# Reduction of a 1024 x 1024 matrix to tridiagonal form: another order of the steps with one to five blocks, products from broadcast vectors, and shared panel ends

## The chip, the cores and the metric

The kernel runs on one core of one Trainium2 chip. Its five engines work from queues of their own: TensorE (PE, with its weight loads as PEld), VectorE (DVE), ScalarE (ACT), GpSimd (POOL) and SyncE (SP, which only starts transfers here). They are ordered by semaphores alone. The metric is the device time of one execution, in microseconds (us).

## The reference

A graph layer works in the eigenvectors of a normalized Laplacian; a second graph layer over the eight batches and two layer normalizations follow. The eigenvectors are what costs time.

```python
def _L0_gnn_ref(features, A, W1, b1, W2, b2):
    deg = jnp.sum(A, axis=0) + jnp.sum(A, axis=1) - jnp.diagonal(A)
    d_inv_sqrt = jnp.where(deg > 0, jax.lax.rsqrt(deg), 0.0)
    L = jnp.diag(deg) - A
    L_norm = d_inv_sqrt[:, None] * L * d_inv_sqrt[None, :]
    _, U = jnp.linalg.eigh(L_norm)
    agg = jnp.einsum('mn,bnd->bmd', U.T, features)
    h = jax.nn.relu(agg @ W1 + b1)
    out = h @ W2 + b2
    return jnp.einsum('nm,bmd->bnd', U, out)
...
x = _layernorm(x + _L0_gnn_ref(x, adj, L0_gnn_W1, L0_gnn_b1, L0_gnn_W2, L0_gnn_b2), axis=-1)
x = _layernorm(x + _L1_gnn_ref(x, L1_gnn_W, adj, L1_gnn_bias), axis=-1)
```

x is 8 x 1024 x 128 and adj is 1024 x 1024, both float32.

## The kernel before

The eigendecomposition has the classical parts: `tridiagonalize` makes the matrix tridiagonal by 1024 Householder steps; eigenvalues and eigenvectors of the tridiagonal matrix follow, then the way back and the layers. The change touches `tridiagonalize` alone.

**Tiling.** A vector of 1024 elements lies as 128 partitions by 8 blocks; the matrix A as eight such blocks of rows. Steps go in blocks of 128 (`kb`), so that n = 8 - `kb` blocks are left ("eight blocks", "five blocks" name these stretches of 128 steps). A block has four panels of 32 steps. Within a panel A isn't changed; its corrections are kept as columns v and w in `VW` and, with the sign turned, in `WVn`. The width w of what is read of them is 16, 32, 48 and 64 in the four quarters of a panel (`SEG` = 8 steps each). At a panel's end `VW` and `WVn` are transposed by TensorE, copied out of PSUM to `VWT` and `WVT`, multiplied, and added to A; A is split anew into three bf16 `parts`.

**One step.** From the current row x and its three bf16 pieces `xe`:

- `split_x` (L221-225, DVE) makes the second and third piece. TensorE multiplies `parts` by `xe` (L417), 3 n² small products, into `av`.
- The sum of squares (ScalarE L359) and the pivot x·unit (GpSimd L468) go as `part` through a product with ones (L402) to all partitions: `al_ps` and `ss_ps`. ScalarE takes the root (L365).
- `panel_products` (DVE L218, L219) and the row at the pivot (GpSimd L472) make `cpart`, and TensorE sums it over partitions (L407, "the correction product") into `c_ps`; `correct` and `sum_correction` (DVE L230, L235) make `corr`.
- From the root DVE makes `half`, `pair`, the shift `sn` (L253), the pivot of v (L257), the second of the pair (L258), the guard against a zero row (L263), the reciprocals `rec` (L267), `r` (L271), `gs` (L286) and `xg` (L289).
- `summed` (L277 or L294), `ax` (L279 or L295) and the dot of v with ax (L144) give `dots`; TensorE sums it to `f_ps` (L425). With seven and eight blocks the dot comes straight from `av`.
- GpSimd makes the column of A (L479), `zc`, `scol`, `u` (L486), the second dot (L489, L492) and `minus_gg` (L494); the columns of `VW` and `WVn` come from ScalarE and GpSimd, a step later.
- `rax` (L298), `y` (L299) and `x` (L302): x = xg·f + y is the next row.

The order on each engine is that of the code. Two constants choose it: with n up to `C_FIRST` = 5 TensorE makes the sums and the correction product ahead of the matrix product; above it between its blocks. With n up to `DOT_LAST` = 6 the dot takes ax. DVE, ScalarE and GpSimd are unrolled, TensorE runs loops. A wait on DVE's own earlier result is written out too (`ch.reach`, `ch.step`), by a counter `dve_done`. An instruction carries one wait; each further wait ahead of it is an instruction of its own in that engine's queue.

## Time and profile before

| | us |
|---|---|
| time, median of 3 runs | 10447.19 |
| lowest and highest | 10445.8, 10449.74 |
| the profiled execution | 10446.82 |
| its span | 10445.0 |
| DVE busy | 7800.0 (75%) |
| PE busy | 5873.8 (56%) |
| POOL busy | 3370.2 (32%) |
| ACT busy | 3157.5 (30%) |
| stretch with 8, 7, 6, 5 blocks | 1250.2, 1094.7, 974.3, 810.5 |
| stretch with 4, 3, 2, 1 blocks | 743.1, 701.8, 665.8, 628.6 |

A stretch is 128 steps and four panel ends, so a step takes between some 8.4 us (eight blocks) and 4.8 us (one block). A busy share of 75% does not make DVE the bound: in a chain of steps each engine idles while others work. What counts is which wait ends last ahead of an instruction, and it differs from stretch to stretch. `us` is a time, `ns` where it is marked so.

### The profile page before, as it was taken

What the parts mean: (1) busy time and instruction counts of PE and PEld (TensorE: products, weight loads), DVE (VectorE), ACT (ScalarE), POOL (GpSimd) and SP (SyncE); (2) the same over time, 40 slices, a digit from 0 to 9 for tenths busy, and PEclk for the clock granted to TensorE, in tenths of its full rate; (3) what the DMA queues carried; (4) which work ended last, traced back from release to release, by engine and by line L of the source; (5) the groups of instructions that cost most, each with busy time, mean ns of one, the idle gap of its engine ahead of it and who ended that gap; (6) DMA issues with size and microseconds to landing.
All of it is one profiled execution on the core that took longest, in us unless ns stands there. A gap on an engine that the chain in (4) does not pass through costs nothing. (4 is left out here: it accounts for less than half of the span.)

```text
span 10445.0 us, 277037 instructions
## 1 busy us (share of the span) xinstructions
PE 5873.8 (56%) x90802; PEld 4965.9 (48%) x90802; DVE 7800.0 (75%) x37370; ACT 3157.5 (30%) x13125; POOL 3370.2 (32%) x13882
## 2 busy tenths in 40 slices
PE   5888888887777777666555554430000001027866
PEld 5777877776666676566555444430000000014433
...
PEclk5555555555555555555555555555555555568988
...
GB/s 22 1 1 1 1 1 1 1 1 1 1 1 1 1 1 1 1 1 1 1 1 1 1 1 1 1 3 1 0 0 0 0 0 0 0 0 10 18 16 16
DMA packets 103591, 30.76 MB, mean 3 GB/s; under 512 B 81587, under 2 KB 99763, under 8 KB 102838
## 3 DMA queue, kind: packets, MB, share of 16 engines
...
## 5 line engine op out<-in xcount | busy, mean ns | idle before, releaser
L417 PEld LDWEIGHTS banks<-xe,parts 128*128 128x128 bf16 x78336 | 2499.7, 107 | 243.9 <-DVE xe L225 202.1
L417 PE MATMUL banks<-xe,parts 128*128 128x3 bf16 x78336 | 2388.9, 167 | 182.1 <-DVE xe L225 166.8
L425 PE MATMUL banks<-dots,ones 128*128 128x1 f32 x2048 | 600.4, 362 | 1292.0 <-DVE dots L144 1292.0
L425 PEld LDWEIGHTS banks<-dots,ones 128*128 128x128 f32 x2048 | 512.8, 311 | 1379.4 <-DVE dots L144 1379.4
L1313 PE MATMUL row<-ident,key 128*128 128x128 f32 x48 | 11.8, 428 | 1526.1 <-DVEq L1239 1526.1
L427 PE MATMUL banks<-dots,ones 128*128 128x1 f32 x2048 | 600.1, 362 | 311.4 <-POOL dots L492 285.1
L1313 PEld LDWEIGHTS row<-ident,key 128*128 128x128 f32 x48 | 9.4, 224 | 1530.7 <-DVEq L1239 1530.7
L407 PE MATMUL banks<-cpart,ones 128*128 128x32 f32 (+3 forms) x2048 | 709.1, 447 | 27.2 <-DVE cpart L219 19.9
L427 PEld LDWEIGHTS banks<-dots,ones 128*128 128x128 f32 x2048 | 512.6, 311 | 399.0 <-POOL dots L492 398.4
L477 POOL TENSOR_TENSOR pivot_sn<-ident,sn 128x1 f32<-128x1 f32 x1024 | 196.1, 191 | 1515.8 <-DVE sn L253 1515.8
L380 ACT ACTIVATE WVn<-u,minus_g 128x8 f32<-128x8 f32 (+7 forms) x1024 | 304.8, 298 | 1174.6 <-POOL u L486 1174.6
L1544 POOL TENSOR_TENSOR B<-B 128x256 f32<-128x256 f32 (+2 forms) x252 | 304.4, 1208 | 1097.5 <-ACT B L1529 1097.5
L402 PE MATMUL banks<-part,ones 128*128 128x2 f32 x2048 | 571.8, 349 | 131.4 <-ACT junk L359 70.4
L402 PEld LDWEIGHTS banks<-part,ones 128*128 128x128 f32 x2048 | 513.7, 311 | 179.3 <-POOL part L468 105.5
L479 POOL TENSOR_TENSOR column<-B,corr 128x8 f32<-128x8 f32 (+7 forms) x1024 | 203.4, 199 | 1223.2 <-DVE corr L235 1223.2
L327 ACT ACTIVATE etab<-sn 128x1 f32<-128x1 f32 x1024 | 207.6, 203 | 1234.8 <-DVE v L257 1234.8
L407 PEld LDWEIGHTS banks<-cpart,ones 128*128 128x128 f32 x2048 | 525.8, 317 | 38.6 <-issue 31.2
L230 DVE TENSOR_TENSOR prod<-VW,banks 128x192 f32<-128x192 f32 (+14 forms) x1024 | 539.0, 526 | 4.1 <-issue 3.1
L235 DVE TENSOR_REDUCE corr<-prod 128x16 f32<-128x256 f32 (+23 forms) x1024 | 534.7, 522 | 0.0
L245 DVE RECIPROCAL rinv<-root 128x1 f32<-128x1 f32 x1024 | 167.0, 163 | 439.5 <-ACT root L365 431.6
L365 ACT ACTIVATE root<-banks,tiny 128x1 f32<-128x1 f32 x1024 | 267.5, 261 | 531.5 <-PE banks L402 531.5
L438 PE MATMUL banks<-WVT,VWT 64*128 64x512 f32 (+3 forms) x496 | 355.6, 887 | 50.3 <-ACT WVT L327 42.4
...
## 6 DMA issues: line engine op xcount, KB each, us to landing
...
```

The costliest lines, as they stand in the source:

```text
L230: TT(prod2[:, B, :, 0:w], VW[:, B, 0:w].rearrange("p b (o n) -> p b o n", o=1).to_broadcast([P, n, 2, w]), c_ps[:, 0:2 * w].rearrange("p ( ...
L235: V.tensor_reduce(corr[:, B, :], prod2[:, B, :, 0:w], AX, ALU.add).then_inc(corr_ready, 1)
L327: return nc.scalar.activation(out, in_, ACT.Copy, scale=scale)
L365: nc.scalar.activation(root[:, :], ss_ps, ACT.Sqrt, bias=tiny[:, 0:1]).then_inc(root_ready, 1)
L380: nc.scalar.activation(minus_gucol(B, s, i), u[:, B], ACT.Identity, scale=minus_g[:, 0:1]).then_inc(gu_ready, 1)
L402: nc.tensor.matmul(banks[:, 4, 0:2], ones[:, :], part[:, :], start=True, stop=True).then_inc(sum_ready, 1)
L407: nc.tensor.matmul(c_ps[:, 0:2 * w], ones[:, :], cpart[:, :, 0:w], start=True, stop=True).then_inc(c_ready, 1)
L417: last = nc.tensor.matmul(av[:, bo, 0:SPLIT], parts[:, k, bi, bo * P:(bo + 1) * P], xe[:, bi, :], start=(k == 0 and bi == kb), stop=(k == ...
L425: nc.tensor.matmul(f_ps, ones[:, :], dots[:, :], start=True, stop=True).then_inc(f_ready, 1)
L427: nc.tensor.matmul(s2_ps, ones[:, :], dots2[:, :], start=True, stop=True).then_inc(s2_ready, 1)
L438: nc.tensor.matmul(psU[:, c % 2, 0:hi - lo], VWT[:, (b - kb) * P:(b - kb + 1) * P], WVT[:, lo - kb * P:hi - kb * P], start=True, stop=True ...
L1544: TT(group(SIDE, k), group(BIG, k), group(NEAR, k), ALU.mult).then_inc(side, 1)
```

## The change

- x lies as a column of a new tile `WVX`, ahead of `WVn`, with a column `units` before it, and DVE's own results x, y, gs and xg get semaphores of their own (`x_new`, `y_ready`, `gs_ready`, `xg_ready`, and `begun_x` for the first piece).
- All steps: gs comes from `rec` and `half` right behind the reciprocals, beside r; the pivot row on GpSimd moves ahead of the wait for x.
- Two to five blocks: DVE makes `part` and the sum of squares itself; GpSimd splits x; `correct` comes ahead of the shift, and guard, reciprocals, gs and r follow the dot.
- Seven and eight blocks: GpSimd makes the second dot from two halves, and `u` after it.
- One block: one product of broadcast x with `WVX` gives both sums and the first correction; a product of the broadcast `units` gives the second; DVE stores w; ScalarE's root comes ahead of the last step's `minus_2a`.
- Panel ends: DVE copies `WVT` while ScalarE copies `VWT`; GpSimd clears `VW` and `WVn`.

```diff
-                                if n <= C_FIRST:
+                                def scale_of_f():
+                                    dve.wait_ge(below_ready, t + 1)
+                                    dve.wait_ge(gs_ready, t + 1)
+                                    TS(xg[:, B], minus_below[:, B], gs[:, 0:1], -4.0, ALU.mult, ALU.mult).then_inc(xg_ready, 1)
+
+                                def scalars():
+                                    dve.wait_ge(rec_ready, t + 1)
+                                    TS(gs[:, :], rec[:, 0:1], g, half[:, 0:1], ALU.mult, ALU.mult).then_inc(gs_ready, 1)
+                                    return ch.done(TS(r[:, :], rec[:, 0:1], half[:, 0:1], 4.0, ALU.mult, ALU.mult))
...
+                                elif n <= C_FIRST:
+                                    TT(part[:, 0:1], x[:, kb:kb + 1], unit, ALU.mult).then_inc(pivot_ready, 1)
+                                    rows_sum(x[:, B], x[:, B], part[:, 1:2], junk2[:, B]).then_inc(norm_ready, 1)
                                     panel_products()
-                                    split_x()
+                                    has_pair = from_root()
+                                    correct()
+                                    shift_of(has_pair)
+                                    sum_correction()
+                                    has_summed = sum_av()
+                                    pivot_of_v()
+                                    ch.reach(has_summed)
+                                    dve.wait_ge(corr_ready, t + 1)
+                                    finish_ax()
+                                    has_pair = second_of_pair()
+                                    dot_ax()
+                                    guard_pair(has_pair)
+                                    reciprocals()
+                                    has_r = scalars()
+                                    scale_of_f()
...
+                                dve.wait_ge(xg_ready, t + 1)
+                                dve.wait_ge(y_ready, t + 1)
                                 dve.wait_ge(f_ready, t + 1)
                                 STT(out=x[:, B], in0=xg[:, B], scalar=f_ps, in1=y[:, B], op0=ALU.mult, op1=ALU.add).then_inc(x_new, 1)
-                                ch.step(STT(out=xe[:, B, 0], in0=xg[:, B], scalar=f_ps, in1=y[:, B], op0=ALU.mult, op1=ALU.add))
+                                STT(out=xe[:, B, 0], in0=xg[:, B], scalar=f_ps, in1=y[:, B], op0=ALU.mult, op1=ALU.add).then_inc(begun_x, 1)
...
-                        V.memset(VW[:, :, :], 0.0).then_inc(cleared, 1)
-                        V.memset(WVn[:, :, :], 0.0).then_inc(cleared, 1)
+                        for lo, hi in halves[kb]:
+                            V.tensor_copy(WVT[:, lo:hi], psT2[:, lo:hi]).then_inc(turned_out, 1)
...
+                                nc.tensor.matmul(c_ps[:, 0:w + 2], x[:, kb:kb + 1].to_broadcast([P, P]), WVX[:, 0:w + 2, kb], start=True, stop=True).then_inc(sum_ready, 1)
+                                if i:
+                                    second_sum(t - 1)
...
+                                nc.tensor.matmul(row_ps[:, 0:w], units[:, kb:kb + 1].to_broadcast([P, P]), WVn[:, 0:w, kb], start=True, stop=True).then_inc(c_ready, 1)
...
+                                if t:
+                                    pool.wait_ge(c_ready, t)
+                                if n <= DIRECT:
+                                    G.tensor_tensor(units[:, kb:kb + 1], ident[:, j:j + 1], ident[:, j:j + 1], ALU.mult).then_inc(unit_ready, 1)
...
+                                else:
+                                    pool.wait_ge(begun_x, t + 1)
+                                    G.tensor_tensor(x_rest[:, B], x[:, B], xe[:, B, 0], ALU.subtract).then_inc(first_x, 1)
+                                    G.tensor_tensor(xe[:, B, 1], x[:, B], xe[:, B, 0], ALU.subtract).then_inc(second_x, 1)
+                                    pool.wait_ge(first_x, small + 1)
+                                    pool.wait_ge(second_x, small + 1)
+                                    G.tensor_tensor(xe[:, B, 2], x_rest[:, B], xe[:, B, 1], ALU.subtract).then_inc(x_ready, 1)
...
+                        G.memset(VW[:, :, :], 0.0).then_inc(cleared, 1)
+                        G.memset(WVn[:, :, :], 0.0).then_inc(cleared, 1)
```

**The order on DVE, five blocks, from the guard to x.** Lines are those of each kernel's own file. Of the waits in brackets the last is the one that the instruction carries; those before it are instructions of their own. Before:

```order
L263 TENSOR_SCALAR pair<-pair,zero 128x2 [waits dve_done,zero_ready]
L267 RECIPROCAL rec<-pair 128x2 [waits g_ready]
L271 TENSOR_SCALAR r<-rec,half 128x1 [waits rec_ready]
L277 TENSOR_REDUCE summed<-banks 128x5 [waits av_ready,v_body,v_ready]
L279 TENSOR_TENSOR ax<-summed,corr 128x5 [waits corr_ready,dve_done]
L144 ISA junk,dots<-v,ax 128x5 [waits ax_ready]
L144 ISA dots 128x1
L286 SCALAR_TENSOR_TENSOR gs<-rec,r 128x1 [waits dve_done]
L289 TENSOR_SCALAR xg<-minus_below,gs 128x5 [waits dve_done,below_ready]
L298 SCALAR_TENSOR_TENSOR rax<-ax,r,zc 128x5 [waits column_ready]
L299 TENSOR_TENSOR y<-rax,nmask 128x5 [waits dve_done]
L302 SCALAR_TENSOR_TENSOR x<-xg,banks,y 128x5 [waits f_ready,dve_done]
```

After, from `summed`:

```order
L267 TENSOR_REDUCE summed<-banks 128x5 [waits av_ready]
L296 SCALAR_TENSOR_TENSOR v<-ident,sn,WVX 128x1 [waits sn_ready]
L270 TENSOR_TENSOR ax<-summed,corr 128x5 [waits corr_ready,dve_done]
L299 SCALAR_TENSOR_TENSOR pair<-sn,banks 128x1
L152 ISA junk,dots<-v,ax 128x5 [waits ax_ready,v_body,v_ready]
L152 ISA dots 128x1
L304 TENSOR_SCALAR pair<-pair,zero 128x2 [waits dve_done,zero_ready]
L308 RECIPROCAL rec<-pair 128x2 [waits g_ready]
L317 TENSOR_SCALAR gs<-rec,half 128x1 [waits rec_ready]
L318 TENSOR_SCALAR r<-rec,half 128x1
L313 TENSOR_SCALAR xg<-minus_below,gs 128x5 [waits gs_ready,below_ready]
L324 SCALAR_TENSOR_TENSOR rax<-ax,r,zc 128x5 [waits column_ready,ax_ready,dve_done]
```

The guard, `rec` and r stood ahead of `summed`; now guard, `rec`, gs and r stand behind the dot, and gs ahead of r.

**The order on DVE, eight blocks, from `ax` to the split of the next x.** Before:

```order
L295 TENSOR_TENSOR ax<-summed,corr 128x8 [waits dve_done]
L298 SCALAR_TENSOR_TENSOR rax<-ax,r,zc 128x8 [waits column_ready,ax_ready]
L299 TENSOR_TENSOR y<-rax,nmask 128x8 [waits dve_done]
L302 SCALAR_TENSOR_TENSOR x<-xg,banks,y 128x8 [waits f_ready,dve_done]
L303 SCALAR_TENSOR_TENSOR xe<-xg,banks,y 128x8
L223 TENSOR_TENSOR x_rest<-x,xe 128x8 [waits x_new,dve_done]
```

After:

```order
L270 TENSOR_TENSOR ax<-summed,corr 128x8 [waits dve_done]
L324 SCALAR_TENSOR_TENSOR rax<-ax,r,zc 128x8 [waits column_ready,ax_ready,dve_done]
L328 TENSOR_TENSOR y<-rax,nmask 128x8 [waits dve_done]
L403 SCALAR_TENSOR_TENSOR WVX<-xg,banks,y 128x8 [waits f_ready,y_ready,xg_ready]
L404 SCALAR_TENSOR_TENSOR xe<-xg,banks,y 128x8
L232 TENSOR_TENSOR x_rest<-WVX,xe 128x8 [waits begun_x,x_new]
```

The instructions are the same, and what they carry differs: `rax` carried `ax_ready`, `x` and `x_rest` carried `dve_done` (of y and of `xe`); now these waits (`ax_ready`, `y_ready`, `begun_x`) are separate.

**The order on GpSimd, one block, from the end of one step to `u` of the next.** Before:

```order
L492 TENSOR_TENSOR dots<-pivot_u,dots 128x1 [waits dots_ready,pivot_u_ready]
L494 TENSOR_TENSOR minus_gg<-rec,minus_g 128x1 [waits tabled]
L468 TENSOR_TENSOR part<-x,ident 128x1 [waits x_new]
L472 TENSOR_TENSOR cpart<-WVn,ident 128x32 [waits gu_ready,v_stored]
L473 TENSOR_TENSOR minus_below<-x,nmask 128x1
L450 TENSOR_TENSOR av_twice<-VW,minus_2a 128x1 [waits a_ready,v_stored]
L453 TENSOR_TENSOR VW<-av_twice,WVn 128x1 [waits twice_ready,gu_ready]
L477 TENSOR_TENSOR pivot_sn<-ident,sn 128x1 [waits sn_ready]
L479 TENSOR_TENSOR column<-B,corr 128x1 [waits corr_ready]
L482 TENSOR_TENSOR zc<-column,zero 128x1 [waits zero_ready,column_ready]
L483 TENSOR_TENSOR scol<-column,sn 128x1
L486 TENSOR_TENSOR u<-scol,ax 128x1 [waits ax_ready,column_ready]
```

After:

```order
L657 TENSOR_TENSOR dots<-pivot_u,dots 128x1 [waits dots_ready,pivot_u_ready]
L659 TENSOR_TENSOR minus_gg<-rec,minus_g 128x1 [waits tabled]
L608 TENSOR_TENSOR WVX<-ident 128x1 [waits c_ready]
L626 TENSOR_TENSOR minus_below<-WVX,nmask 128x1 [waits x_new]
L630 TENSOR_TENSOR pivot_sn<-ident,sn 128x1 [waits sn_ready]
L632 TENSOR_TENSOR column<-B,corr 128x1 [waits corr_ready]
L635 TENSOR_TENSOR zc<-column,zero 128x1 [waits zero_ready,column_ready]
L636 TENSOR_TENSOR scol<-column,sn 128x1
L651 TENSOR_TENSOR u<-scol,ax 128x1 [waits ax_ready,column_ready]
```

`part`, the pivot row and the two instructions that stored w have gone; `units` (L608, into `WVX`) stands behind `minus_gg`.

## Rows read from the trace of the kernel before

**Rows 1.** The page's part 2: granted clock in 40 slices of the span.

```profile
PEclk5555555555555555555555555555555555568988
```

**Rows 2.** Windows: eight blocks and what follows; busy us and instructions by engine, clock.

```profile
114.50:1364.70 1250.20, 1078.32 (x25811) 969.67 (x25811) 913.53 (x4042) 345.73 (x1553) 348.93 (x1663) 0.51 0.01 1
...
6983.50:10445.00 3461.50, 944.28 (x3146) 538.51 (x3146) 2250.82 (x7295) 782.35 (x1351) 749.13 (x568) 0.62 0.02 5
```

**Rows 3.** Groups of DVE, eight blocks: busy us, mean ns, idle before, releaser.

```profile
L144 DVE CUSTOM_DVE_ANT_1 junk<-banks,v,partial 128x24 f32<-128x24 f32 x127 | 30.8, 243 | 110.5 <-PE banks L417 110.5
...
L302 DVE SCALAR_TENSOR_TENSOR x<-xg,banks,y 128x8 f32<-128x8 f32 x128 | 29.5, 231 | 4.5
L263 DVE TENSOR_SCALAR pair<-pair,zero 128x2 f32<-128x2 f32 x128 | 29.3, 229 | 14.5 <-DVE pair L258 0.9
```

**Rows 4.** Timeline of DVE, one step with five blocks; start, duration, idle before.

```profile
3660.16 0.22 DVE L263 TENSOR_SCALAR pair<-pair,zero 128x2 f32<-128x2 f32 x1
3660.41 0.17 DVE L267 RECIPROCAL rec<-pair 128x2 f32<-128x2 f32 x1
3660.61 0.21 DVE L271 TENSOR_SCALAR r<-rec,half 128x1 f32<-128x1 f32 x1
3661.02 0.17 DVE L277 TENSOR_REDUCE summed<-banks 128x5 f32<-128x15 f32 x1 [0.20 <-PE banks L417]
3661.23 0.17 DVE L279 TENSOR_TENSOR ax<-summed,corr 128x5 f32<-128x5 f32 x1
3661.43 0.17 DVE L144 CUSTOM_DVE_ANT_0 junk<-v,ax 128x5 f32<-128x5 f32 x1
...
3661.78 0.23 DVE L289 TENSOR_SCALAR xg<-minus_below,gs 128x5 f32<-128x5 f32 x1
3661.92 0.22 DVE L298 SCALAR_TENSOR_TENSOR rax<-ax,r,zc 128x5 f32<-128x5 f32 x1
3662.17 0.18 DVE L299 TENSOR_TENSOR y<-rax,nmask 128x5 f32<-128x5 f32 x1
3662.39 0.23 DVE L302 SCALAR_TENSOR_TENSOR x<-xg,banks,y 128x5 f32<-128x5 f32 x1
```

**Rows 5.** TensorE in that step, and all of GpSimd's minus_below.

```profile
3658.30 0.61 PE L407 MATMUL banks<-cpart,ones 128*128 128x32 f32 x2
3658.72 2.17 PE L417 MATMUL banks<-xe,parts 128*128 128x3 bf16 x75
...
L473 POOL TENSOR_TENSOR minus_below<-x,nmask x1024: 183/198/732, 86.5 to 6979.2; 128x8 f32<-128x8 f32 x22, 128x5 f32<-128x5 f32 x22, 128x2 f32<-128x2 f32 x22, 128x7 f32<-128x7 f32 x21
```

**Rows 6.** Timeline of DVE, one step with two blocks: root's reciprocal and x.

```profile
5954.72 0.16 DVE L245 RECIPROCAL rinv<-root 128x1 f32<-128x1 f32 x1 [0.31 <-ACT root L365]
...
5958.09 0.23 DVE L302 SCALAR_TENSOR_TENSOR x<-xg,banks,y 128x2 f32<-128x2 f32 x1
```

**Rows 7.** Timeline of one step with one block: TensorE, then GpSimd.

```profile
6572.70 0.56 PE L402 MATMUL banks<-part,ones 128*128 128x2 f32 x2
6573.14 0.69 PE L407 MATMUL banks<-cpart,ones 128*128 128x64 f32 x2
...
6575.92 0.19 POOL L486 TENSOR_TENSOR u<-scol,ax 128x1 f32<-128x1 f32 x1 [0.38 <-DVE ax L279]
...
6576.67 0.19 POOL L494 TENSOR_TENSOR minus_gg<-rec,minus_g 128x1 f32<-128x1 f32 x1
```

**Rows 8.** A panel end: ScalarE, DVE; DVE's memsets; a GpSimd row of like size.

```profile
385.98 1.07 ACT L327 ACTIVATE VWT<-banks 64x512 f32<-64x512 f32 x2 [6.84 <-PE banks L432]
386.95 1.07 ACT L327 ACTIVATE WVT<-banks 64x512 f32<-64x512 f32 x2
...
389.30 1.48 DVE L174 TENSOR_TENSOR B<-B,banks 128x512 f32<-128x512 f32 x2 [2.09 <-PE banks L438]
...
L312 DVE MEMSET WVn<- x32: 485/485/485, 386.7 to 6987.1; 128x512 f32 x32
...
L1544 POOL TENSOR_TENSOR B<-B 128x512 f32<-128x512 f32 x56 | 71.0, 1268 | 177.9 <-ACT B L1529 177.9
```

343 lines of the change are left out of this document (225 added, 118 removed).

## The prediction

> **What bounds the kernel now.** I read the page's clock row first, then busy time by stretch, then one step of the tridiagonalization engine by engine. TensorE is granted half its clock all through it, the 1.2 GHz level [rows 1], so the clock is not what the change moves. The tridiagonalization runs from 114.5 to 6983.5 us; the 3461.5 us behind it run code that the diff leaves alone [rows 2]. What counts is 1024 dependent steps, from one x to the next.
>
> No engine is full in a step; a loop through all five is. With eight blocks DVE idles for the matrix product 110.5 us in 127 steps (.87 a step) [rows 3]: there the path is x, its split, TensorE, dots, ax, rax, y, x. With five blocks, one step reads: TensorE's correction product starts at 3658.30, its matrix product at 3658.72, DVE's idle wait for it ends at 3661.02 after .20 us, and from there DVE's own instructions run to the end of x at 3662.62 [rows 4, 5]. The guard, the reciprocal and r (3660.16 to 3660.82) lie ahead of that wait, in time that would otherwise be idle. With two blocks no wait for the product is left in front of DVE: its instructions are the path from root to x [rows 6].
>
> **The price of a wait.** An instruction carries one wait; each further one is an instruction of its own. What starts right behind an instruction on which it depends shows a gap of 4.5 us in 128 if it carries that wait (.035 us; x), and 14.5 in 128 where the late one is the separate one (.113; the guard, which carries its wait for zero) [rows 3]. So a late wait that loses its carried place costs .078. The order shows three such places in every step with six to eight blocks: the split of x (waits for xe, carries x_new), rax (ax separate, r carried) and x (y separate, xg carried). With two to five it is two: the dot (ax) and x (y).
>
> The Trainium skill, page "VectorE: DVE Perf Modes", section "The DRAIN you can't avoid", says that a semaphore after each DVE operation costs nothing extra; if that held for the extra wait too, the first rival below would come true, while the rows say .078 for each.
>
> **Eight, seven and six blocks.** All three places lie on the path: 3 x .078 = .23. What goes with gs (it no longer follows r, nor xg the dot chain) was hidden in the wait for the product. Eight: .23 x 128 = +30. Seven: the same in the first half, .16 in the second, where DVE reaches the product late and gs without its wait gives back .07: +25. Six: summed now carries its wait for the product (-.08) and xg follows the dot directly, but gs stands ahead of summed, and the dot's wait for ax is separate. In the first quarter DVE has idle time for it, +.03; then I take .19, .27, .27 by the same count: 32 x .76 = +24. Bounds for the three together: 0 (the waits run into the idle time) and +120 (.078 at four places of all 384 steps). The split of pivot_u on GpSimd feeds only s2, which isn't waited for in these steps: 0.
>
> **Five blocks.** Here the new order costs most. From the start of summed the old order runs 1.60 to the end of x [rows 4], and its separate wait puts .12 more before it: 1.72. The new order from the same event, by distances between starts in the same rows: carried wait .02; summed to ax .21 (v between them is covered); to dot .28 (.20 and a separate wait); read .09; guard .07; guard to reciprocal .25; to gs .20; gs to xg .32 (its own .21 and a separate wait); rax .14; to x .47 + .08; x .23. Sum 2.36, +.64. Every one of guard, reciprocal and scalars was ahead of the product's wait before and is behind it now, and no other engine is late there: f needs the dot and one small product, .6 us. The product itself comes a little later, since DVE makes part and the norm (.22 of issue) ahead of the panel product and so of TensorE's correction product, which stands in front of the matrix product in its queue [rows 5]; the split of x that went to GpSimd is not what TensorE waits for. I take +.05 to +.1: together .75. In the last quarter the old order is itself limited by DVE (its product and reduction grow with w), and I take .45. 32 x (.7 + .75 + .75 + .45) = +85. Bounds +50 and +110.
>
> **Four, three and two blocks.** With two blocks and w = 48 the old path from the root's reciprocal to x is 5954.72 to 5958.09 = 3.37 [rows 6]. New: five scalar instructions .46, the product .35 + .04, reduction .25, summed and v .20, dot .27, guard .16, reciprocal .26, gs .20, xg .32, rax .14, y .25, x .29 (the distances are those of the walk above): 3.19, -.18. Sn, the second of the pair and the hand-over after each small product now fill gaps of other instructions. The root comes .07 sooner, as DVE makes both sums itself, but the panel product a little later: I take -.21 there, and by the same walk -.27, -.22, -.21, -.08 for the four widths: -25. Four blocks lie between: the product's wait still ends later than DVE's own chain in the narrow widths, so +.30, +.22, +.15, +.13 = +26; three: -.24, -.21, -.10, +.06 = -16. Bounds for the three: -70 and +50.
>
> **One block.** Before, part, its sum (.56) and root [rows 7]. Now one product makes both sums and the correction: its like with 64 columns is .69, and the two-column one .56 to .60. But it needs GpSimd's units, which stands behind u, pivot_u, dots2 and minus_gg; u to minus_gg is .75 between starts in the profile [rows 7], and the column ahead of them waits for the second row product, which DVE now makes after the dot. By spacing units ends some .4 after x, and the root is .25 later than before. Less -.07 in the rest: +.13 to +.22, +24. A weight load of a broadcast x has no like in the trace. Its nearest row is the plain load and product: 0 to +.3 a step (+38).
>
> **Panel ends.** TensorE's update waits for both copies on ScalarE, 385.98 and 386.95 to 388.02; with WVT copied on DVE beside VWT it can start .97 earlier [rows 8]. 16 ends with two chunks x .97 and 16 smaller ones of .1 to .5: -21. The memsets go to GpSimd, .485 each on DVE [rows 8]. Its nearest row is a two-input 128x512 of 1.268: two of these take 2.5 of the 2.3 us that pass before DVE's first update is ready, +.3 x 32 = +10 at worst by that row, 0 by DVE's. At twice that row, +80; I take 0.
>
> **Sum:** 30 + 25 + 24 + 85 + 26 - 16 - 25 + 24 - 21 = +152. The profiled execution took 10446.8 us, the median 10447.2; they are the same here. Forecast 10600.
>
> **Rivals.**
> (A) The other side: an added wait costs nothing. The forecast holds 3 x 256, 3 x 128 and 2 x 640 = 2432 late separate waits, 190 us. Without them 10600 - 190 = 10410, faster. It decides once such a wait costs less than .016. For it: the order alone does not show which of the waits is the late one. Against: the guard shows .113 on the mean of 128 steps [rows 3].
> (B) GpSimd's new work is slow: the memsets at 2.5 us each (+80 as above), or the broadcast product at its upper bound (+38). 10640 to 10720. For it: GpSimd's two-input row is 2.6 times DVE's memset of the same shape [rows 8]. Against: a memset reads nothing.
> (C) The x split on GpSimd is held up by DVE's panel product. minus_below runs .198 at the median and .732 at most [rows 5], and that product stands beside it. The split's three operations end about 1.1 us after x, the correction product at 1.6; one operation held for .53 is still hidden, two put the matrix product .5 late in the widest quarter of two to five blocks: 128 x .5 = +64, 10665. It decides from .5 us of delay. Against: the product is that long only with w = 64.
> The Trainium skill, "GPSIMD Engine Reference", section "Specifications", says that GpSimd's memory interfaces are shared with VectorE and contend with DVE instructions that have two SBUF inputs, as that product does; by that all three operations would be held, which is (C) with 1.1 us in place of .5.
> (D) Gains cancel losses: five blocks lose only .3 a step (+38) because the product is late enough to hide the chain, and the waits cost half: 10447 + 152 - 47 - 95 = 10457.
>
> **How the numbers follow.** Forecast .80 (10540 to 10650), B and C .09, A .06, D .05. The range takes the bounds of the blocks' terms, B's lower part and C: 10530 to 10690. A measurement tells about .2% (21 us) from no change. Faster .07, within .2% .03, slower .90.
>
> **What would show it.** Each step right: with eight blocks gaps of .11 at the split, rax and x, and a step .2 longer; with five, idle time at summed grown to .8 or so, guard to r behind the dot, and a step of 5.9 instead of 5.2; with two, a step of about 4.6 instead of 4.8; panel ends 1 us shorter. Wrong: if gaps stay .035 (A), if TensorE's matrix product waits for x_ready (C), if the first update at a panel end waits for cleared (B), or if the new five-block step is no longer because something else had been late.

## The result and the profile after

| | before | after |
|---|---|---|
| time, median, us | 10447.99 | 10591.60 |
| lowest and highest | 10445.8, 10449.74 | 10584.87, 10608.12 |
| ratio, 95% interval | | 1.014 [1.0122, 1.0157] |
| the profiled execution | 10446.82 | 10584.87 |
| DVE, ACT, POOL busy | 7800.0, 3157.5, 3370.2 | 7661.1, 2921.5, 3601.6 |

The kernel is 1.4% slower, 144 us; the forecast was 10600 within 10530 to 10690. The profiled execution of the changed kernel is the shortest of its four, 138 us above before's. DVE and ScalarE are busy for less time than before and the kernel is slower: busy time was not what set the end.

The windows of the changed kernel, one line for each stretch from eight blocks to one (columns as in [rows 2]: from and to, length, busy us of the five engines, clock):

```profile
114.90:1355.20 1240.30, 1068.43 (x25812) 961.91 (x25813) 902.82 (x4041) 328.40 (x1545) 405.33 (x1929) 0.52 0.01 1
1355.20:2442.70 1087.50, 899.32 (x20027) 811.27 (x20027) 843.33 (x4015) 309.33 (x1529) 396.40 (x1928) 0.51 0.01 1
2442.70:3451.00 1008.30, 741.61 (x15007) 669.08 (x15007) 764.16 (x3738) 306.46 (x1510) 336.76 (x1674) 0.51 0.01 1
3451.00:4347.20 896.20, 621.59 (x10757) 558.67 (x10757) 672.90 (x3713) 257.53 (x1240) 382.96 (x1928) 0.50 0.01 1
4347.20:5114.60 767.40, 502.17 (x7243) 449.19 (x7243) 614.35 (x3637) 241.21 (x1188) 377.95 (x1928) 0.51 0.01 1
5114.60:5806.70 692.10, 417.52 (x4537) 371.98 (x4537) 557.30 (x3625) 232.80 (x1181) 368.27 (x1928) 0.50 0.01 1
5806.70:6457.00 650.30, 348.10 (x2597) 313.03 (x2597) 512.62 (x3613) 225.95 (x1171) 360.10 (x1923) 0.50 0.01 1
6457.00:7138.40 681.40, 281.65 (x1415) 250.01 (x1415) 472.39 (x3696) 207.26 (x1025) 221.59 (x1277) 0.50 0.00 1
```

Against before (1250.2, 1094.7, 974.3, 810.5, 743.1, 701.8, 665.8, 628.6 us) the stretches changed by -9.9, -7.2, +34.0, +85.7, +24.3, -9.7, -15.5 and +52.8 us, +154.5 together. The clock is at the same level. Taking each stretch apart by the distance between the ends of consecutive x updates gives this; "steps" is what lies within panels, summed over the stretch, the forecast is beside it, and the last two columns are medians of one step:

| blocks | forecast, steps | measured, steps | step at w = 16, 32, 48, 64: before | after |
|---|---|---|---|---|
| 8 | +30 | +1.0 | 8.38 8.43 8.48 8.58 | 8.36 8.43 8.51 8.60 |
| 7 | +25 | -3.1 | 7.22 7.24 7.48 7.94 | 7.14 7.23 7.48 7.99 |
| 6 | +24 | +38.6 | 6.39 6.50 6.78 7.21 | 6.50 6.77 7.21 7.64 |
| 5 | +85 | +86.4 | 5.21 5.37 5.60 6.12 | 5.91 6.13 6.35 6.61 |
| 4 | +26 | +26.9 | 4.85 5.12 5.38 5.70 | 5.21 5.33 5.55 5.85 |
| 3 | -16 | -7.5 | 4.81 4.97 5.17 5.37 | 4.64 4.84 5.08 5.44 |
| 2 | -25 | -12.7 | 4.77 4.83 4.97 5.10 | 4.59 4.70 4.83 5.03 |
| 1 | +24 | +55.0 | 4.76 4.76 4.79 4.82 | 5.13 5.19 5.26 5.32 |
| panel ends | -21 | -30.0 | | |

The rest of the span, which the diff does not touch, was 16.8 us shorter (3444.7 against 3461.5). Two windows of it, before and after, over the same work: the column ahead of the last two is the granted clock.

```profile
9483.50:9583.50 100.00, 70.89 (x292) 48.15 (x291) 32.65 (x128) 4.10 (x4) 0.00 (x0) 0.83 0.00 1
```

```profile
9638.40:9738.40 100.00, 66.94 (x294) 40.35 (x295) 33.29 (x121) 6.14 (x6) 0.00 (x0) 1.00 0.00 1
```

The granted clock is 1.00 here, the 2.4 GHz level throughout, where the mean was .83 before. The code of this part is the same in every kernel of this document, and over their traces it took between 3444.7 us (the changed kernel's, the shortest) and 3468.5 us, while medians of unchanged steps repeat within .03 us or so. So the difference of 16.8 us is not put down to the change, and the experiments are read by stretches and steps where that decides.

**Five blocks**, a step with w = 16, timeline of DVE in the changed kernel from `summed` on:

```profile
3703.24 0.17 DVE L267 TENSOR_REDUCE summed<-banks 128x5 f32<-128x15 f32 x1 [1.04 <-PE banks L512]
...
3703.45 0.15 DVE L270 TENSOR_TENSOR ax<-summed,corr 128x5 f32<-128x5 f32 x1
...
3703.78 0.18 DVE L152 CUSTOM_DVE_ANT_0 junk<-v,ax 128x5 f32<-128x5 f32 x1
...
3703.94 0.23 DVE L304 TENSOR_SCALAR pair<-pair,zero 128x2 f32<-128x2 f32 x1
3704.20 0.17 DVE L308 RECIPROCAL rec<-pair 128x2 f32<-128x2 f32 x1
3704.40 0.27 DVE L317 TENSOR_SCALAR gs<-rec,half 128x1 f32<-128x1 f32 x1
3704.59 0.20 DVE L318 TENSOR_SCALAR r<-rec,half 128x1 f32<-128x1 f32 x1
3704.78 0.23 DVE L313 TENSOR_SCALAR xg<-minus_below,gs 128x5 f32<-128x5 f32 x1
3704.92 0.22 DVE L324 SCALAR_TENSOR_TENSOR rax<-ax,r,zc 128x5 f32<-128x5 f32 x1
3705.17 0.16 DVE L328 TENSOR_TENSOR y<-rax,nmask 128x5 f32<-128x5 f32 x1
3705.43 0.23 DVE L403 SCALAR_TENSOR_TENSOR WVX<-xg,banks,y 128x5 f32<-128x5 f32 x1
```

From the start of `summed` to the end of x are 2.42 us (3703.24 to 3705.66) where [rows 4] had 1.60, and the idle time ahead of `summed` has grown from .20 to 1.04 us. The guard (3703.94) stands behind the dot. gs takes .27, not .21.

**Eight blocks**, groups of DVE in that stretch of the changed kernel (columns as in [rows 3]):

```profile
L152 DVE CUSTOM_DVE_ANT_1 junk<-banks,v,partial 128x24 f32<-128x24 f32 x127 | 30.8, 243 | 124.3 <-PE banks L512 124.2
...
L403 DVE SCALAR_TENSOR_TENSOR WVX<-xg,banks,y 128x8 f32<-128x8 f32 x128 | 29.5, 230 | 12.3 <-DVE y L328 0.9
...
L324 DVE SCALAR_TENSOR_TENSOR rax<-ax,r,zc 128x8 f32<-128x8 f32 x128 | 28.9, 226 | 11.6
...
L232 DVE TENSOR_TENSOR x_rest<-WVX,xe 128x8 f32<-128x8 f32 x127 | 21.2, 167 | 13.0
```

The gaps ahead of x, rax and the split are 12.3, 11.6 and 13.0 us in 128 (.09 to .10 each), where a carried wait shows .035; the forecast had .11. Yet the steps are no longer than before (+.03 at most), and DVE idles for the matrix product 124.3 us in place of 110.5.

### The profile page after: what moved, and what is told of

Its sections match the earlier page's. It is cut to its first block and busy times, and to the rows that moved or that the text cites. A ratio compares the mean times of both kernels' runs of the same rounds, so it can differ in the third digit from the quotient of the medians.

```text
span 10583.1 us, 277348 instructions
## 1 busy us (share of the span) xinstructions
PE 5818.6 (55%) x90802; PEld 4922.0 (47%) x90802; DVE 7661.1 (72%) x37482; ACT 2921.5 (28%) x11797; POOL 3601.6 (34%) x15098
## 3 DMA queue, kind: packets, MB, share of 16 engines
HBM read 17.31 MB, written 6.64 MB: 2 GB/s over the span
## 5 line engine op out<-in xcount | busy, mean ns | idle before, releaser
L518 PE MATMUL banks<-dots,ones 128*128 128x1 f32 x2048 | 600.4, 362 | 955.6 <-DVE dots L152 955.6
L518 PEld LDWEIGHTS banks<-dots,ones 128*128 128x128 f32 x2048 | 512.9, 311 | 1051.2 <-DVE dots L152 1051.2
L545 PE MATMUL banks<-part,ones 128*128 128x2 f32 x1792 | 500.7, 349 | 404.2 <-DVE part L152 403.5
L507 PE MATMUL banks<-dots,ones 128*128 128x1 f32 x2048 | 594.9, 360 | 215.4 <-POOL dots L657 126.1
L1714 POOL TENSOR_TENSOR B<-B 128x256 f32<-128x256 f32 (+2 forms) x252 | 303.8, 1206 | 1097.5 <-ACT B L1699 1097.5
L545 PEld LDWEIGHTS banks<-part,ones 128*128 128x128 f32 x1792 | 449.3, 311 | 444.0 <-DVE part L353 442.8
L507 PEld LDWEIGHTS banks<-dots,ones 128*128 128x128 f32 x2048 | 518.7, 314 | 291.6 <-POOL dots L657 171.9
L550 PE MATMUL banks<-cpart,ones 128*128 128x64 f32 (+3 forms) x1792 | 619.2, 447 | 35.8 <-DVE cpart L241 27.9
L491 ACT ACTIVATE WVX<-u,minus_g 128x8 f32<-128x8 f32 (+7 forms) x1024 | 304.7, 298 | 997.0 <-POOL u L648 741.5
L246 DVE TENSOR_TENSOR prod<-VW,banks 128x512 f32<-128x512 f32 (+17 forms) x896 | 506.8, 566 | 32.6 <-PE banks L550 22.2
L251 DVE TENSOR_REDUCE corr<-prod 128x16 f32<-128x512 f32 (+24 forms) x896 | 510.0, 569 | 0.5 <-issue 0.2
L550 PEld LDWEIGHTS banks<-cpart,ones 128*128 128x128 f32 x1792 | 454.8, 314 | 50.3 <-issue 43.7
L1716 POOL TENSOR_TENSOR B<-B 128x256 f32<-128x256 f32 (+2 forms) x252 | 369.2, 1465 | 19.8
```

Of the source, the lines that this page charges most:

```text
L246: TT(prod2[:, B, :, 0:w], VW[:, B, 0:w].rearrange("p b (o n) -> p b o n", o=1).to_broadcast([P, n, 2, w]), c_ps[:, 0:2 * w].rearrange("p ( ...
L251: V.tensor_reduce(corr[:, B, :], prod2[:, B, :, 0:w], AX, ALU.add).then_inc(corr_ready, 1)
L491: nc.scalar.activation(minus_gucol(B, s, i), u[:, B], ACT.Identity, scale=minus_g[:, 0:1]).then_inc(gu_ready, 1)
L507: nc.tensor.matmul(s2_ps, ones[:, :], dots2[:, :], start=True, stop=True).then_inc(s2_ready, 1)
L518: nc.tensor.matmul(f_ps, ones[:, :], dots[:, :], start=True, stop=True).then_inc(f_ready, 1)
L545: nc.tensor.matmul(banks[:, 4, 0:2], ones[:, :], part[:, :], start=True, stop=True).then_inc(sum_ready, 1)
```

## The experiments

Each kernel is the changed one with a short edit, unless it says otherwise.

### The second dot (e1)

```diff
-                                if n > DOT_LAST:
+                                if False:
                                     pool.wait_ge(pivot_sn_ready, t + 1)
```

This is GpSimd's branch; the other branch makes `u` first.

> The changed kernel with one part undone: with seven and eight blocks GpSimd again makes u first and then the second dot from it, as before the change. Theory: the steps with eight and seven blocks stayed as long as before, although DVE's gaps at the split, rax and x grew, because the second dot now comes earlier and TensorE's product of it (s2), which stands in its queue ahead of the next matrix product, no longer holds that up. Undone, these steps grow by .15 to .25 us, the 256 of them by 40 to 60 us, and the wait ahead of the matrix product ends with s2 again. Rival: s2 was never late and the grown gaps lie in other idle time; then the steps stay within .03 us of 8.36, 8.43, 8.51, 8.60 and 7.14, 7.23, 7.48, 7.99. Steps with six blocks and fewer are untouched by either.

Measured: 10619.56 us in one execution. Steps with eight blocks 8.46, 8.52, 8.58, 8.65 (+.10, +.10, +.07, +.05 against the changed kernel), with seven 7.28, 7.33, 7.49, 7.99 (+.14, +.10, +.01, 0); +20 us within these panels, half of the least that was expected, in the right place.

TensorE's timeline at the start of one such step with w = 48, before, changed, and undone (x ended at 578.20, 576.42 and 601.33):

```profile
578.48 0.59 PE L427 MATMUL banks<-dots,ones 128*128 128x1 f32 x2 [0.65 <-POOL dots L492]
579.11 0.24 PE L417 MATMUL banks<-xe,parts 128*128 128x3 bf16 x3
```

```profile
576.21 0.59 PE L507 MATMUL banks<-dots,ones 128*128 128x1 f32 x2 [0.28 <-POOL dots L647]
577.24 0.21 PE L512 MATMUL banks<-xe,parts 128*128 128x3 bf16 x2 [0.44 <-DVE xe L234]
```

```profile
601.58 0.58 PE L507 MATMUL banks<-dots,ones 128*128 128x1 f32 x2 [0.74 <-POOL dots L657]
602.21 0.34 PE L512 MATMUL banks<-xe,parts 128*128 128x3 bf16 x7
```

Before, the product of the second dot (s2, L427) starts .28 after x and the matrix product (L417) stands behind it until .91. In the changed kernel s2 (L507) is over .38 after x and the matrix product starts at .82, when x is split. Undone, s2 starts at .25 again and the matrix product at .88.

So two chains lead from ax to the next matrix product: rax, y, x and its split on DVE, and u, the second dot and s2 on GpSimd and TensorE. Before, the second ended last. By the medians with eight blocks and w = 16, the end of x comes .73 after the end of ax before and .84 in the changed kernel (the separate waits of rax and x), and the matrix product starts .90 after x before and .77 in the changed kernel. The sums are 1.63 and 1.61: what the late waits cost, the earlier second dot gives back. That is why the steps did not move.

In e1 the chain through s2 ends last again, so none of the three late waits costs anything there. The +.09 that e1 shows over before lies in that chain itself: s2 starts 1.00 after the end of ax before and 1.09 in e1. GpSimd's u, before and in e1:

```profile
L486 POOL TENSOR_TENSOR u<-scol,ax 128x8 f32<-128x8 f32 x128 | 25.8, 201 | 207.4 <-DVE ax L295 207.4
```

```profile
L651 POOL TENSOR_TENSOR u<-scol,ax 128x8 f32<-128x8 f32 x128 | 30.5, 238 | 199.1 <-DVE ax L270 199.1
```

The second dot (L492, L657) takes .213 in place of .191 too. Why both are slower in e1 is not shown.

### Carried waits (e2)

The same instructions; only which wait is written first, and so carried, changes. Four of the seven places (the others are the shift, rax and the split of x):

```diff
                                 def dot_ax():
+                                    dve.wait_ge(ax_ready, t + 1)
                                     dve.wait_ge(v_ready, t + 1)
                                     if n > 1:
                                         dve.wait_ge(v_body, t + 1)
-                                    dve.wait_ge(ax_ready, t + 1)
...
+                                    ch.reach(has)
                                     dve.wait_ge(zero_ready, t + 1)
-                                    ch.reach(has)
...
+                                    dve.wait_ge(gs_ready, t + 1)
                                     dve.wait_ge(below_ready, t + 1)
-                                    dve.wait_ge(gs_ready, t + 1)
...
+                                dve.wait_ge(y_ready, t + 1)
                                 dve.wait_ge(xg_ready, t + 1)
-                                dve.wait_ge(y_ready, t + 1)
                                 dve.wait_ge(f_ready, t + 1)
```

> The changed kernel with the same instructions and the same waits, but each of DVE's instructions carries the wait that ends last (y for x, ax for rax and for the dot, xe for the split, gs for xg, the pair for sn and for the guard), and the others are separate. Theory: a late separate wait costs .06 us on DVE wherever DVE's chain is the path. Eight, seven and six blocks: three places, -.18 a step (-70 us in all); five to two blocks: dot, xg and x, -.18 a step (-92); one block: five places, up to -.3 (-38). Together -150 to -200 us, about 10420. Rival: another product in TensorE's queue (s2, or f) is late at once, and less than a third is got back: -20 to -60 us.

Measured: 10408.82 us, ratio to before .9958 [.9941, .9975]: 183 us less than the changed kernel, and faster than before. Within panels the stretches gained 20, 26, 40, 21, 22, 21, 21 and 18 us against the changed kernel. Groups of DVE with eight blocks:

```profile
L327 DVE SCALAR_TENSOR_TENSOR rax<-ax,r,zc 128x8 f32<-128x8 f32 x128 | 31.9, 249 | 4.5
...
L408 DVE SCALAR_TENSOR_TENSOR WVX<-xg,banks,y 128x8 f32<-128x8 f32 x128 | 29.6, 231 | 5.1 <-DVE y L331 0.7
...
L231 DVE TENSOR_TENSOR x_rest<-WVX,xe 128x8 f32<-128x8 f32 x127 | 21.2, 167 | 4.4
```

The gaps are back at .035 to .04, .055 to .07 less at each of the three places, while rax itself takes .249 in place of .226. With eight blocks a step is .16, .17, .20 and .10 shorter in the four widths. This is the largest effect of one edit in the study, and it comes from the order of lines that look interchangeable. Not all of it undoes the change: the guard's and xg's late waits were there before too (a gap of 14.5 us in 128 steps ahead of each with eight blocks), so e2 ends below before.

The forecast's rival A (an added wait is free) falls with it. The Trainium skill, page "VectorE: DVE Perf Modes", section "The DRAIN you can't avoid", says of eight copies in a row that a semaphore after each costs nothing extra. By these runs a second, separate wait that ends last costs some .06 on DVE; behind the result that a carried one waits for, the gap is .035.

### The pivot row (e3)

```diff
                                     G.tensor_tensor(part[:, 0:1], x[:, kb:kb + 1], ident[:, j:j + 1], ALU.mult).then_inc(pivot_ready, 1)
+                                    if n > C_FIRST:
+                                        pivot_row()
```

and not ahead of the wait for x there.

> The changed kernel with one part undone: with six to eight blocks GpSimd makes the pivot row after x and part, as before, not ahead of the wait for x. Theory: with six blocks and w of 32 and more that row runs beside DVE's update of x and stretches it (.35 us where it takes .23 with other blocks). Undone, x takes .23 again and the steps with six blocks and w = 32, 48, 64 are .12 us shorter, 12 us in all; with eight and seven blocks, where the row ends up behind x anyway, nothing moves. Rival: x is long there for another reason (it is released by TensorE's f there); then it stays .35 and nothing moves.

Measured: 10585.38 us in one execution; steps with six blocks 6.51, 6.77, 7.20, 7.63, as in the changed kernel. x with six blocks, changed and e3:

```profile
L403 DVE SCALAR_TENSOR_TENSOR WVX<-xg,banks,y 128x6 f32<-128x6 f32 x128 | 36.4, 285 | 31.5 <-PE banks L518 31.0
```

```profile
L403 DVE SCALAR_TENSOR_TENSOR WVX<-xg,banks,y 128x6 f32<-128x6 f32 x128 | 29.4, 230 | 31.5 <-PE banks L518 31.0
```

The cause of the stretch was right (.285 on the mean to .230), the gain was not there: with w = 64 the row now runs beside the second instruction of the split, which takes .30 in place of .16, and the matrix product starts .90 after x and not .78. The collision moved to the next instruction in the same chain. What these rows do say is what bounds x with six blocks: 31.0 of the 31.5 us of idle time end with TensorE's f (L518), which follows the dot. So what stands ahead of the dot counts: e2, which shortens the waits there, took 40 us from this stretch, and gs, moved behind the dot in e8, another 10. Seven blocks gained .05 at w = 48 and .06 at w = 64.

### The guard ahead of the product's wait (e4)

```diff
+                                    if n > 3:
+                                        pivot_of_v()
+                                        guard_pair(second_of_pair())
+                                        reciprocals()
+                                        has_r = scalars()
+                                        has_summed = sum_av()
+                                        ch.reach(has_summed)
+                                        dve.wait_ge(corr_ready, t + 1)
+                                        finish_ax()
+                                        dot_ax()
```

> The changed kernel with the guard, the reciprocals, gs and r back ahead of the wait for the matrix product with five and four blocks, and nothing else undone there. Theory: this order alone makes the loss with five blocks. Steps with five blocks go back to within .15 us of the kernel before (5.2 to 5.35 at w = 16, from 5.91), -75 to -95 us in that stretch, and with four blocks to 4.9 to 5.8, -20 to -35 us. Rival: the product comes late by the new order of DVE's first instructions, or by GpSimd's split of x; then under half comes back and idle time at summed shrinks by less than .3 us.

Measured: 10624.41 us, ratio 1.0162 [1.0145, 1.0179]; slower than the changed kernel. Steps with five blocks 5.36, 5.73, 6.32, 6.90: at w = 16 .55 of the .70 came back, at w = 64 another .29 was lost, -20 us in all where -75 to -95 was expected. With four blocks all widths lost (5.29, 5.55, 5.99, 6.48), +44 us. DVE's `summed` in the changed kernel, with five and four blocks, and before with four:

```profile
L267 DVE TENSOR_REDUCE summed<-banks 128x5 f32<-128x15 f32 x128 | 22.2, 173 | 86.2 <-PE banks L512 86.2
...
L267 DVE TENSOR_REDUCE summed<-banks 128x4 f32<-128x12 f32 x128 | 21.5, 168 | 21.6 <-PE banks L512 19.9
```

```profile
L277 DVE TENSOR_REDUCE summed<-banks 128x4 f32<-128x12 f32 x128 | 20.4, 159 | 0.2 <-issue 0.2
```

In e4 this idle time is 0 in both stretches, and yet only a part of the time came back with five blocks and none with four: with the chain ahead of it, `summed` starts later than the product allows. The theory holds only in the narrow steps with five blocks. DVE with five blocks at w = 64 in e4, and what TensorE does with the dot:

```profile
3829.51 0.82 DVE L251 TENSOR_REDUCE corr<-prod 128x10 f32<-128x640 f32 x1
...
3830.70 0.25 DVE L304 TENSOR_SCALAR pair<-pair,zero 128x2 f32<-128x2 f32 x1
...
3831.49 0.16 DVE L267 TENSOR_REDUCE summed<-banks 128x5 f32<-128x15 f32 x1
...
3833.00 0.31 DVE L414 SCALAR_TENSOR_TENSOR WVX<-xg,banks,y 128x5 f32<-128x5 f32 x1 [0.26 <-PE banks L529]
```

```profile
3832.28 0.58 PE L529 MATMUL banks<-dots,ones 128*128 128x1 f32 x2 [1.75 <-DVE dots L152]
```

From the reduction (3829.51) to `summed` 1.98 us pass, 1.06 in the changed kernel; the chain of guard, reciprocal and scalars fills them. Behind `summed`, x then waits .26 for f (L529) and takes .31 beside GpSimd's row. In the changed kernel that chain runs while f is made. Both orders hide something: before `summed` the chain hides behind the matrix product, behind the dot it hides f. The first was worth more with five blocks and w = 16 and 32, the second at w = 64 and with four blocks.

### DVE's order as before with five and four blocks (e7)

```diff
+                                elif 3 < n <= C_FIRST:
...
+                                    shift_of(from_root())
+                                    correct()
+                                    pivot_of_v()
+                                    has_pair = second_of_pair()
+                                    sum_correction()
+                                    guard_pair(has_pair)
+                                    reciprocals()
+                                    has_r = only_r()
+                                    has_summed = sum_av()
```

`only_r` and `only_gs` are the two halves of `scalars`; gs stands behind the dot.

> The changed kernel with DVE's order from the root on as before the change with five and four blocks (shift, correction product, v and the second of the pair, reduction, guard, reciprocals, r, then summed, ax, dot, gs, xg); part and the norm stay on DVE and the split of x on GpSimd. Theory: the loss with five and four blocks is all in that order, and putting the guard first alone did not get it back in wide steps because it left the correction ahead of the shift, with every gap of the chain open. Steps with five blocks 5.3, 5.45, 5.7, 6.2 us (within .15 of before), with four 4.9, 5.1, 5.4, 5.75: -80 us and -25 us. Rival: in wide steps the loss is from DVE's extra first instructions (part and norm); then w = 64 stays above 6.4 and 5.85.

Measured: 10564.78 us in one execution; five blocks 5.40, 5.63, 5.97, 6.46 (-46 us), four 5.22, 5.48, 5.75, 6.03 (+18 us). Against e4, w = 64 gained .44 and .45. Two things differ there, the place of the correction and that of gs, which e7 puts behind the dot; together they were a good part of e4's loss, and they were not taken apart. But +.19 to +.37 over before is left with five blocks and an even +.35 with four, and at w = 64 the steps stayed above both marks set for the rival (6.4, 5.85): the order is not all of it. The carried waits are .11 to .21 a step of the rest, by e2; DVE's first instructions are not, with five blocks, by e10 below. What remains at w = 48 and 64 (+.15 and +.22 in the combination) was not taken apart and stays open. With four blocks both e4 and e7 put the order back and both are slower than the changed kernel, while e2's waits alone took back 22 of the 27 us; what the order costs there by itself is not shown.

### One block: its code taken out (e5), and one instruction moved (e9)

```diff
-        DIRECT = 1
+        DIRECT = 0
```

> The changed kernel with the special code for one block taken out: the last 128 steps run the code of two to five blocks. Theory: the one-block code loses because the root comes .45 us later than before (TensorE's first product waits for GpSimd's units and for a separate wait). Without it the steps with one block are like those with two, or shorter: 4.5 to 4.9 us in place of 5.13 to 5.32, 60 to 80 us less in that stretch; no other stretch moves. Rival: the late part is DVE's own chain there (two row products, the store of w); then the steps with one block lose under .2 us, 25 us.

```diff
+                                if n <= DIRECT and (j + 1) % PW:
+                                    pool.wait_ge(c_ready, t + 1)
+                                    G.tensor_tensor(units[:, kb:kb + 1], ident[:, j + 1:j + 2], ident[:, j + 1:j + 2], ALU.mult).then_inc(unit_ready, 1)
                                 pool.wait_ge(corr_ready, t + 1)
                                 G.tensor_tensor(column
```

> The changed kernel with one instruction moved: with one block GpSimd makes the units of the next step ahead of column, not behind minus_gg at the step's end. Theory: units is what TensorE's first product waits for, so it starts .1 to .25 us sooner after x and the steps with one block are that much shorter (-15 to -30 us). Rival: the separate waits on TensorE or x itself set that start; then it moves by less than .05 and nothing else does.

Measured: e5 10533.83 us, steps 4.52, 4.55, 4.60, 4.69 (-76 us in them); e9 10532.96 us, steps 4.50, 4.57, 4.62, 4.68 (-79 us). One moved instruction gave .63 a step, over twice the upper end of what was expected, and as much as taking the code out. GpSimd, TensorE and ScalarE at the start of a step in the changed kernel (x ended at 6697.36), then e9 (at 6676.12):

```profile
6697.65 0.19 POOL L608 TENSOR_TENSOR WVX<-ident 128x1 f32<-128x1 f32 x1
```

```profile
6698.16 0.64 PE L528 MATMUL banks<-WVX 128*128 128x34 f32 x2 [1.71 <-POOL WVX L608]
```

```profile
6698.90 0.26 ACT L471 ACTIVATE root<-banks,tiny 128x1 f32<-128x1 f32 x1 [1.61 <-PE banks L528]
```

```profile
6676.29 0.64 PE L528 MATMUL banks<-WVX 128*128 128x34 f32 x2 [1.08 <-DVE WVX L403]
```

```profile
6677.03 0.26 ACT L471 ACTIVATE root<-banks,tiny 128x1 f32<-128x1 f32 x1 [0.97 <-PE banks L528]
```

The units end .48 after x and the product starts .32 later, .80 after x; released by x itself it starts at .17. The root follows at 1.54 and .91 (before: 1.07). So with the units early the one-block steps are .14 to .26 shorter than before. The code for two to five blocks, which e5 runs there, does as well, so the special products brought nothing of their own in these runs; and e2 shows that late waits cost another .11 to .17 a step in them.

The .32 is not the price of waiting for four things. The wait for the units is written first, and behind it TensorE's queue holds three small instructions, for registers and for the other waits, which run at 6697.87, 6697.97 and 6698.07, ahead of the load at 6698.16. The wait for x is written last, and the same product starts .17 after x when that ends last. Before, GpSimd's part released its product (L402, two waits) after .20. So here the wait that ends last was cheaper written last, the reverse of DVE; no run tried it for the units.

### Panel ends alone (e6)

The kernel before, with only this part:

```diff
-                        V.memset(VW[:, :, :], 0.0).then_inc(cleared, 1)
-                        V.memset(WVn[:, :, :], 0.0).then_inc(cleared, 1)
+                        for lo, hi in halves[kb]:
+                            V.tensor_copy(WVT[:, lo:hi], psT2[:, lo:hi]).then_inc(turned_out, 1)
...
+                        G.memset(VW[:, :, :], 0.0).then_inc(cleared, 1)
+                        G.memset(WVn[:, :, :], 0.0).then_inc(cleared, 1)
```

> The kernel before with only the panel ends changed (DVE copies WVT beside ScalarE's VWT, GpSimd clears VW and WVn). Expected: panel ends 20 to 30 us shorter in all, by about 1 us each with eight to five blocks and less after, and no step inside a panel moves. Rival: part of the 30 us that the changed kernel's panel ends gained comes from the other edits (the first step of a panel); then this gives 10 to 15 us only.

Measured: 10431.6 us in one execution, beside 10446.33 for before. Panel ends -24.7 us, of it 9.1, 5.4, 3.3 and 1.0 with eight to five blocks, so 2.3 for each of the first four and not 1; no median of a step moved by more than .01, though the sum of all steps came out 8.1 us longer, by single steps that last up to .3 more. The changed kernel's other 5 us are within what the sum varies by (-23 to -32 in the other runs with the same panel ends).

### The kernel before with two waits exchanged (e12)

```diff
-                                dve.wait_ge(zero_ready, t + 1)
                                 ch.reach(has_pair)
+                                dve.wait_ge(zero_ready, t + 1)
...
-                                dve.wait_ge(below_ready, t + 1)
                                 ch.reach(has_gs)
+                                dve.wait_ge(below_ready, t + 1)
```

> The kernel before, with only the place of two waits changed: the guard carries its wait for the pair and xg its wait for gs, and zero and minus_below are waited for separately; no instruction moves. Theory: each is .06 to .08 us sooner. With four blocks and fewer both lie on the path, -.13 to -.16 a step (-65 to -80 us); with five and six blocks only part of it, -.03 to -.08 (-10 to -20); with seven and eight both lie in idle time. About 10360. Rival: a separate wait costs nothing where the waited result is DVE's own (the .113 was the guard's own start); then within 20 us of before.

Measured: 10420.41 us, ratio .9975 [.9966, .9984]: 28 us less, where some 90 were expected. The gain came with seven blocks (-10 us, where none was expected: .15 and .16 a step at w = 48 and 64, as much as both waits) and with six (-11 us); with five to two there was none, with one -5 us. xg and x with three blocks, before and in e12:

```profile
L289 DVE TENSOR_SCALAR xg<-minus_below,gs 128x3 f32<-128x3 f32 x128 | 29.2, 228 | 14.1 <-DVE gs L286 0.5
...
L302 DVE SCALAR_TENSOR_TENSOR x<-xg,banks,y 128x3 f32<-128x3 f32 x128 | 29.0, 227 | 4.9 <-DVE y L299 0.4
```

```profile
L289 DVE TENSOR_SCALAR xg<-minus_below,gs 128x3 f32<-128x3 f32 x128 | 29.2, 228 | 4.8 <-DVE gs L286 0.2
...
L302 DVE SCALAR_TENSOR_TENSOR x<-xg,banks,y 128x3 f32<-128x3 f32 x128 | 29.1, 227 | 12.2 <-DVE y L299 0.4
```

The guard had nothing to give: with five blocks and fewer DVE reduces the correction between the pair and the guard, and the gaps ahead of the guard were under .4 us in 128 steps before. xg's gap fell by .07 a step, and x's rose by .06: x now waits for f, whose separate wait is over .045 ahead of x, where it was over .08 ahead of it before. That leaves x some .035 sooner after ax. The rest went in the next step. What ended TensorE's idle time ahead of the product of part (us, times), before and in e12:

```profile
L402 PE MATMUL banks<-part,ones x2048: 240/352/354, 107.7 to 6979.4; 128*128 128x2 f32 x187
...
  POOL part L468: 105.5, 600
```

```profile
L402 PE MATMUL banks<-part,ones x2048: 238/352/354, 108.0 to 6951.8; 128*128 128x2 f32 x187
...
  POOL part L468: 7.5, 30
```

Before, it waited for part 600 times; in e12 30 times, because s2 stands ahead of it in TensorE's queue. s2 hangs on GpSimd's chain (u, pivot_u, dots2), which starts at ax. That chain did not get shorter but .05 longer (1.05 from the end of ax to s2 in place of 1.00), as pivot_u takes .234 in place of .191, which is not explained. Relative to the end of x, s2 starts at -.135 in place of -.22, the product of part at .54 in place of .48 and the root .07 later. So before the change these steps had three chains of nearly equal length: DVE's own, the one through f and the one through s2. The changed order, with the guard behind the dot, puts the dot and u earlier relative to x (s2 starts 1.03 to .67 ahead of the end of x with five to two blocks), s2 is over in time, and there e2's waits gave .1 to .2 a step.

### The combination (e8), and the beginning of a step (e10)

e8: the changed kernel with the waits of e2, e7's order with five blocks alone, the units of e9, and with six blocks

```diff
-                                    has_r = scalars()
+                                    has_r = scalars() if n > DOT_LAST else only_r()
...
                                         dot_ax()
+                                        only_gs()
                                         scale_of_f()
```

> What the runs pointed to, together: the changed kernel with the late waits carried, gs behind the dot with six blocks, with five blocks DVE's order from the root on as before the change, and the units of one block made ahead of column. By sums over the stretches: the carried waits gave -177 us inside the steps; five blocks from 5.70, 5.96, 6.22, 6.50 to 5.2, 5.45, 5.8, 6.3 (-50); six blocks -.06 to -.15 (-13); one block -.6 (-75). From 10409 to about 10270; 1.7% below the kernel before. Rival: once the waits are carried, f or s2 is late in these steps and half of it is lost, 10340.

Measured: 10276.79 us (10270.81 to 10283.34), ratio to before .9837 [.9824, .9850]; 1.6% faster than before, 315 us below the changed kernel. Steps with six blocks 6.37, 6.41, 6.64, 7.08; five 5.18, 5.43, 5.75, 6.34; four 5.01, 5.16, 5.38, 5.74; two 4.36, 4.53, 4.70, 4.92; one 4.38, 4.41, 4.45, 4.51. Against e2 that is -51 us with five blocks, -81 with one and -10 with six, close to the -50, -75 and -13 expected. With six blocks gs behind the dot costs .11 at w = 16 and gains .23 at w = 48 and 64.

```diff
+        OWN = 4
...
                                 elif n == C_FIRST:
-                                    TT(part[:, 0:1], x[:, kb:kb + 1], unit, ALU.mult).then_inc(pivot_ready, 1)
-                                    rows_sum(x[:, B], x[:, B], part[:, 1:2], junk2[:, B]).then_inc(norm_ready, 1)
                                     panel_products()
+                                    dve.wait_ge(begun_x, t + 1)
+                                    split_x()
```

> The kernel of the combination with one more part undone: with five blocks DVE splits x itself behind the panel product and ScalarE and GpSimd make norm and pivot, as before the change. It tells what the new beginning of a five-block step costs by itself. Theory: DVE's part, norm and its read ahead of the panel product put the correction product, and the matrix product behind it, .05 to .1 later; undone, the steps with five blocks are .05 to .15 shorter at w = 16 and 32 (5 to 15 us) and about even at w = 64, where DVE's chain saves the split. Rival: the new beginning is a gain throughout, and the steps grow by .1 to .2.

Measured: 10275.81 us, ratio .9838 [.9823, .9853], the same as e8. Steps with five blocks 5.22, 5.42, 5.87, 6.32 against 5.18, 5.43, 5.75, 6.34: +3 us in the stretch's steps. Neither theory nor rival holds: over the stretch it makes little difference who splits x and makes part and norm. At w = 48 alone the new beginning gains .12; why there is not shown.

## Why the prediction was right in its sum, and where its steps failed

The total came out within 9 us of the median (10600 against 10591.6), and the sum over the tridiagonalization at +152 against +154.5. That closeness is in good part luck. Of the nine terms three came out right in size, four were off in size and two were wrong: eight and seven blocks came 29 and 28 us lower than forecast and the panel ends 9 lower, against 15, 9, 12 and 31 us higher with six, three, two and one. And the part behind, which the sum held unchanged, was 16.8 us shorter in the trace.

- **Five blocks, +85: right (+86.4).** The walk from `summed` to x gave 2.36 with the carried wait and was 2.42 from start to end. Idle time at `summed` grew as said. The matrix product did not come .05 to .1 later: it started .04 sooner after x at w = 16 and .03 later in the other widths. e4 confirms the order as the cause at w = 16 (.55 of .70), and e7 and e2 give back 46 and 21 us of the stretch. At w = 64 the order alone does not explain it: there the place of the correction or of gs, and f, count too, which the prediction took as one lump (.45, measured .49).
- **Four blocks, +26: right in number (+26.9), the cause not shown.** Idle time at `summed` grew from .2 to 21.6 us, as the step "the product's wait still ends later than DVE's own chain in the narrow widths" has it. But the old order put back made these steps slower still (e4 +44, e7 +18 us), and late waits alone account for 22 of the 27 us (e2). How much of the term is the order's stays open, and the near number owes something to luck.
- **The price of a late separate wait, .078: right where it was read, mis-sized elsewhere.** The guard's gap with eight blocks fell from 14.5 to 4.6 us in e12, .077 a step. At the split, rax and x it is .055 to .07, by the gaps with and without (e2). e2's 183 us, spread over the 3300 or so places that its expectation counted (three in each step with two to eight blocks, five with one), are .055 for each; places differ, as one block gave .15 for its five and six blocks .24 to .34. The sum held 190 us for 2432 places.
- **Eight and seven blocks, +30 and +25: wrong (+1.0, -3.1).** The step that failed is "The split of pivot_u on GpSimd feeds only s2, which isn't waited for in these steps: 0." s2 stands in TensorE's queue ahead of the next matrix product and was what that product waited for, so its coming sooner gave back the .11 that the late waits put between ax and x. e1 shows it: .10 a step at w = 16 and 32. The trace of before has the row that says so: TensorE sits idle for GpSimd's second dot (L427, above), and its product ends where the matrix product begins.
- **Six blocks, +24: mis-sized (+38.6).** With this many blocks x waits for f, so that all that stands ahead of the dot counts in full: late waits (e2 took back 40 us) and gs with its .27 (e8 another 10). x itself also took .285 beside GpSimd's moved row, which the sum had at nothing (though e3 shows that taking it away gains nothing).
- **Three and two blocks, -16 and -25: half of it (-7.5, -12.7).** The signs and the course over w were right. gs is a .27 instruction with two operands per partition, not the .21 of its nearest row, and the root came .04 sooner, not .07.
- **One block, +24: wrong in size (+55.0).** The term had the right cause, units behind minus_gg, and its end at .4 after x was .48. What it missed is that the product starts .32 after it, not .20, so the root came at 1.54 after x: .47 later, not .25. e9 shows that this was all of it: .63 a step.
- **Panel ends, -21: right (-24.7 alone, -30.0 in the changed kernel).** Neither of rival B's parts came: no update waited for GpSimd's memsets, and the weight load of a broadcast x takes .31 at the median, as the plain load of L402 does.
- **Rival C** (GpSimd's split late) did not come: with five blocks at w = 64 the split ended 1.25 after x and the correction product 2.14. **Rival D** fell with the total.
